# More idle transposes on TensorE, in more places, in a fused four-layer graph network kernel

## What was changed

Six more entries of `SPARE` (after each `mix`) make a bank count as unused in more stretches, up to a named step of the same slot; an entry is now skipped where that ending step has already been passed. `WARM` has three numbers changed (27 to 22, 5 to 12, 1 to 6) and 15 new places. The idle transposes go from 142 to 218: 81 more at 17 places, 5 fewer ahead of the first step. The order of all other steps stays as it was.

```diff
--- before.py
+++ after.py
@@ -427,11 +427,16 @@
     return [x for _, _, x in sorted(order)]
 
 
-WARM = {(SETUP, "aturn", 0): 27, (SETUP, "wturn", 0): 12, (0, "proj", 0): 8, (1, "pturn", 0): 23,
-        (SETUP, "wturn", 4): 13, (2, "pturn", 5): 3, (1, "down", 0): 3, (1, "spturn", 0): 5, (1, "score", 2): 1,
+WARM = {(SETUP, "aturn", 0): 22, (SETUP, "wturn", 0): 12, (0, "proj", 0): 8, (1, "pturn", 0): 23,
+        (SETUP, "wturn", 4): 13, (2, "pturn", 5): 3, (1, "down", 0): 3, (1, "spturn", 0): 12, (1, "score", 2): 6,
         (2, "score", 0): 2, (0, "score", 2): 4, (3, "score", 2): 1, (3, "spturn", 1): 16, (3, "spturn", 5): 10,
-        (3, "score", 7): 5, (0, "spturn", 7): 9}
-SPARE = {("turn", LN0): (1, 0, ("proj", 0)), ("turn", LN1): (0, 0, ("proj", 1)), ("turn", LN2): (1, 0, ("msg", 0)),
+        (3, "score", 7): 5, (0, "spturn", 7): 9, (2, "turn", 0): 5, (SETUP, "spread", 4): 3, (SETUP, "bvo", 0): 5,
+        (1, "pturn", 2): 8, (1, "dst", 4): 6, (2, "pturn", 4): 6, (3, "pturn", 1): 4, (3, "dst", 1): 1,
+        (0, "up", 0): 9, (1, "spturn", 3): 5, (3, "turn", 1): 2, (3, "proj", 5): 5, (2, "oturn", 0): 2,
+        (3, "spturn", 6): 4, (0, "spturn", 6): 4}
+SPARE = {("mix", 0): (1, 0, ("turn", LN1)), ("mix", 5): (1, 0, ("eturn", H1)), ("mix", 1): (1, 0, ("dst", 3)),
+         ("mix", 2): (0, 0, ("dst", 4)), ("mix", 3): (1, 0, ("mix", 4)), ("mix", 4): (0, 0, ("proj", 5)),
+         ("turn", LN0): (1, 0, ("proj", 0)), ("turn", LN1): (0, 0, ("proj", 1)), ("turn", LN2): (1, 0, ("msg", 0)),
          ("turn", LN3): (0, 0, ("q", 0)), ("dst", 0): (1, 0, ("pturn", 0)), ("dst", 5): (1, 0, ("pturn", 5)),
          ("eturn", H1): (0, 0, ("up", 0)), ("up", 0): (1, 0, ("down", 0)), ("down", 0): (0, 0, ("turn", LN2)),
          ("nbr", 0): (1, 0, ("turn", LN3)), ("smix", 0): (0, 3 * P, ("smix", H3 // 2 - 1)), ("wo", 0): (0, 0, None)}
@@ -449,7 +454,8 @@
         unused = {key: use for key, use in unused.items() if (use[0], use[3]) != x}
         if s != SETUP and step in SPARE:
             bank, col, end = SPARE[step]
-            unused[x] = s, bank, col, end
+            if (s, end) not in found:
+                unused[x] = s, bank, col, end
     return found
```

## The program it belongs to

```python
# x: (32, 256, 256) f32, adj: (256, 256) int32, symmetric
h = relu(layernorm(x)); x = x + L0(h)   # one-head graph attention (leaky 0.2, mask, softmax, mix)
h = relu(layernorm(x)); x = x + L1(h)   # four-head graph attention, elu, output attention, elu, FFN, layernorm
h = relu(layernorm(x)); x = x + L2(h)   # deg*(x Wi + b) + adj (x Wj)
h = relu(layernorm(x)); x = x + L3(h)   # 8-head masked attention with q, k, v, o projections
```

## Where the time went without the edit

| | before |
|---|---|
| median of 3 runs | 277.84 us (277.15 to 278.07) |
| profiled execution, its own time | 277.57 us |
| its span on the slowest core (core 3) | 275.8 us |
| spans of the 8 cores | 272.6 to 275.8 us |
| TensorE busy | 250.5 us (91%) |
| VectorE busy | 198.1 us (72%) |
| ScalarE busy | 186.1 us (67%) |
| GpSimd busy | 85.8 us (31%) |
| chain that ended last | PE 31%, DVE 29%, ACT 13%, issue 12% |

### One profiled run, no edit

The page is one execution under the profiler, slowest core; times in us unless marked ns, Lnnn a source line. Parts: engine busy times, 40 slices in busy tenths (PEclk is TensorE's granted clock), DMA queues, the critical chain, the costliest instruction groups (busy, mean ns, idle before and its releaser), DMA issues.

```text
span 275.8 us, 5476 instructions; the slowest of 8 cores (272.6 to 275.8 us)
## 1 busy us (share of the span) xinstructions
PE 250.5 (91%) x1778; PEld 216.0 (78%) x1778; DVE 198.1 (72%) x678; ACT 186.1 (67%) x487; POOL 85.8 (31%) x160
## 2 busy tenths in 40 slices
PE   7779989999789998999999889899798999989885
PEld 7668878888677796799897788798677987777663
DVE  1798983598889987896685757786777867755343
ACT  1487966775598868757746735454667889888880
POOL 2280141600325041242268543586433300000000
PEclk9999999999799999799999999999999999999999
DMA  6993000000000000000000000007680077241002
GB/s 171 281 297 94 1 2 1 0 4 0 0 0 1 2 1 2 1 0 2 0 0 2 1 0 2 0 1 152 130 179 2 0 166 171 66 99 40 1 2 76
DMA packets 10706, 13.48 MB, mean 49 GB/s; under 512 B 1169, under 2 KB 7350, under 8 KB 10678
## 3 DMA queue, kind: packets, MB, share of 16 engines
q1 hardware_dynamic: 10630, 13.12, 18.9%
q10 hardware_dynamic: 48, 0.01, 0.0%
HBM read 5.79 MB, written 1.05 MB: 25 GB/s over the span
## 4 chain that ended last, share of the span: by engine, by line
PE 31%; DVE 29%; ACT 13%; issue 12%; DVEq 5%; POOL 3%; DMA 2%; SPq 2%; POOLq 1%; ACTq 0%
DVE LG L1098 5%; DVE LG L1089 5%; PE bankA L1325 4%; PE bankB L1410 4%; PE bankB L1552 3%; PE bankB L1562 3%; ACT PLAIN L868 3%; PE bankB L1325 3%; PE bankA L1426 3%; DMA STACKS<-PARTS 2%; SPq L693 2%; DVE junk L960 2%; DVE EL L960 2%; PE bankB L1423 2%; ACT PR L882 2%
## 5 line engine op out<-in xcount | busy, mean ns | idle before, releaser
L768 POOL TENSOR_TENSOR STACKS<-EL,STACKS 128x256 fp32r<-128x256 f32 x24 | 19.2, 821 | 55.5 <-ACT STACKS L915 55.5
L868 ACT ACTIVATE PLAIN<-LG,NMX 128x256 f32<-128x256 f32 x48 | 23.9, 504 | 4.0 <-DVE NMX L1098 3.6
L1098 DVE CUSTOM_DVE_ANT_0 LG<-LG,LK 128x256 f32<-128x256 f32 x48 | 21.3, 484 | 4.3 <-ACT LK L860 3.3
L837 ACT ACTIVATE HN<-PLAIN,NMR,RS 128x256 f32<-128x256 f32 x32 | 17.5, 595 | 9.8 <-POOL NMR L737 9.7
L860 ACT ACTIVATE LK<-LG 128x512 f32<-128x512 f32 x24 | 15.1, 629 | 11.7 <-DVE LG L1089 11.7
L1410 PE MATMUL bankB<-ident,PR 128*128 128x128 f32 x128 | 18.8, 277 | 3.4 <-DVE SMX L1238 2.7
L732 POOL TENSOR_TENSOR NM<-zero,MV 128x2 f32<-128x2 f32 x20 | 4.1, 204 | 53.6 <-DVE MV L1058 53.6
L894 ACT ACTIVATE PT<-bankB 128x512 f32<-128x512 f32 x32 | 18.9, 593 | 2.1 <-PE bankB L1410 2.1
L1410 PEld LDWEIGHTS bankB<-ident,PR 128*128 128x128 f32 x128 | 14.0, 140 | 6.8 <-issue 5.0
L1423 PE MATMUL bankB<-PT,UNDER 128*128 128x256 f32 x64 | 17.7, 427 | 0.8 <-ACT PT L894 0.7
L1238 DVE CUSTOM_DVE_ANT_0 LG<-bankB,mask 128x256 f32<-128x256 f32 x32 | 12.2, 421 | 8.2 <-PE bankB L1513 8.2
(11 more groups left out here) (239 smaller groups left out, 814.1 us busy)
## 6 DMA issues: line engine op xcount, KB each, us to landing
STACKS<-PARTS SPq DMA_DIRECT2D x48, 128.0 KB, 2.5
PLAIN<-in_x SPq DMA_DIRECT2D x4, 256.0 KB, 6.0
UNDER<-in_L_gnn_W_heads SPq DMA_DIRECT2D x4, 256.0 KB, 7.4
UNDER<-in_L_gnn_W_out SPq DMA_DIRECT2D x1, 1024.0 KB, 10.4
out_dram<-UNDER SPq DMA_DIRECT2D x4, 256.0 KB, 2.2
UNDER<-in_L_gnn_W SPq DMA_DIRECT2D x1, 512.0 KB, 8.3
UNDER<-in_L_gnn_W SPq DMA_DIRECT2D x1, 256.0 KB, 3.9
LK<-in_adj SPq DMA_DIRECT2D x1, 256.0 KB, 5.5
```

The source lines that it names most:

```text
L768: ins = pool.tensor_tensor(EQ[s][:, c * H1 + e, :], EL[s][:, c, :], ER[s][:, e * K + c, :].bitcast(f32), ALU.subtract)
L837: ins = act.activation(HN[s][:, t, :], src[s][:, t, :], f, bias=NMR[s][:, t:t + 1], scale=RS[s][:, t:t + 1])
L868: ins = act.activation(PR[s][:, t, :], LG[s][:, t, :], ACT.Exp, bias=NMX[s][:, t:t + 1], scale=-1.0, accum_out=SUM[g % 2][s][:, t:t + 1])
L1098: ins = dve.tensor_tensor_reduce(out=LG[s][:, t, :], in0=LG[s][:, t, :], in1=LK[s][:, t, :], scale=-SLOPE[g], scalar=3.0e38, op0=ALU.add, ...
```

## On the chip

The edit hardly moved the run time (-0.34%).

| | before | after |
|---|---|---|
| median of 20 runs | 277.82 us | 277.12 us |
| ratio, 95% interval | | 0.9966 (0.9953 to 0.9979) |
| profiled execution, its own time | 277.57 us | 276.50 us |
| its span on the slowest core | 275.8 us (core 3) | 274.6 us (core 4) |
| spans of the 8 cores | 272.6 to 275.8 us | 272.6 to 274.6 us |

What follows compares the result with a forecast made beforehand. The prediction took TensorE's clock, falling after half-idle stretches, to cost the slowest core time. Its terms, -4.0 - 0.6 + 1.6 = -3.0 us, gave 274.8 us, with a range of 271.8 to 278.3.

Steps and rivals of the forecast that it cites:

- The clock falls, and filling the waits stops it: At 73 to 75 and 110 to 112 us TensorE's clock was 0.50 after half-idle stretches; idle transposes fill the waits.
- Each fall costs 2 us, so 4 us for both: If the dips at 73 and 110 us both go, the slowest core gains about 4 us, 2 us per dip.
- A third of the 9.8 us of fills overruns and costs 1.6 us: Of the 81 new transposes' 9.8 us, a third outlasts its waits, half of this on the chain: 1.6 us lost.
- Five transposes fewer at the start give 0.6 us: Ahead of the first step, five fewer of 27 transposes take off 0.6 us if the first loads are in.
- The strongest way to a slower kernel: Clock still falls around the dips, later attention-stage fills overrun: 3 us lost, 0.6 won, about 280.2 us; slower by over 0.3%: 0.14.

## Looking back

### Why the prediction was right in its direction and three times too large

The main cause of the measured 0.9 us gain: idle transposes in two waits of TensorE near 70 us keep its clock at 1.00 where it fell to 0.50 on about half of the cores at 72 us. In 28 executions of the kernel before on one chip, the cores with a mean clock of 0.988 or less, as both falls leave it, took 275.3 us in the mean (94 core spans), and those with 0.990 to 0.994, as one fall leaves it, 273.5 us (113). After the change 2 of 152 core spans had a clock of 0.988 or less. With only those 14 transposes added the kernel was 0.47% faster than before (0.9931 to 0.9975); with all the others and not those 14 it was at 0.9983 (0.9964 to 1.0002), no gain that can be told from zero.

Point by point:

- **The clock falls, and filling the waits stops it.** Right. On 4 of 8 profiled cores of the kernel before it fell at 72 us and on 7 near 108 us; after the change on none at either place, in two profiled executions. But other falls were left: two of the 8 cores profiled first had one near 15 us, and over 19 executions 28 of 152 core spans had a mean clock of 0.994 or less. These took 274.6 us in the mean, the others 273.35 us, and in 13 of the 19 executions one of them was the slowest core (in one of these level with another). Where those falls lay in the executions that were not profiled isn't known. The Trainium skill, page "TensorE: Matmul & The Clock Gate", section "Part 4: PE-mode transpose", says of transposes that they don't count as busy in the way matmuls do. Here 14 idle transposes were enough to keep the clock up on all 8 cores at 72 us, so the measurement decides against that for this kind.
- **Each fall costs 2 us, so 4 us for both.** This is the step that failed. The first cost 1.5 us on three cores and 2.3 on a fourth, read between two fixed instructions of VectorE (11.0 or 11.8 us in place of 9.51). The second cost 0.05 to 0.25 us: half clock was nearly free there, since little on the chain waited for that work. On core 3 before, ScalarE gave its result late and VectorE waited for it:

```profile
113.25 0.94 DVE L1098 CUSTOM_DVE_ANT_0 LG<-LG,LK 128x256 f32<-128x256 f32 x1
114.12 0.08 DVE L1098 DVE_READ_ACCUMULATOR2_ANT NMX<- 128x1 f32 x1
114.75 0.43 DVE L1145 TENSOR_SCALAR EL<-HN 128x512 f32<-128x512 f32 x1 [0.56 <-ACT HN L901]
```

  while on core 3 after, VectorE did not wait, but the same instruction took longer:

```profile
112.07 0.94 DVE L1104 CUSTOM_DVE_ANT_0 LG<-LG,LK 128x256 f32<-128x256 f32 x1
112.94 0.08 DVE L1104 DVE_READ_ACCUMULATOR2_ANT NMX<- 128x1 f32 x1
112.94 0.94 DVE L1151 TENSOR_SCALAR EL<-HN 128x512 f32<-128x512 f32 x1
```

  From the end of one group of instructions to the end of the next it is 114.20 to 115.18 us before and 113.02 to 113.88 us after, 0.98 against 0.86. The prediction priced both falls from the difference of two cores' spans, 3.2 us, although both cores had the second fall and they also differed by 1.1 us at their first loads (VectorE's first work on the weights ended at 9.25 us on one and 8.15 us on the other) and by 0.6 us near 190 us.
- **A third of the 9.8 us of fills overruns and costs 1.6 us.** Wrong: nothing that can be seen was lost. No stretch of VectorE's stream but the one with the late landing grew by more than 0.03 us in the mean.
- **Five transposes fewer at the start give 0.6 us.** Wrong, for its condition that the loads are in by then didn't hold. The transposes took 4.88 us in place of 5.97, but TensorE then waited for the load instead, as its first step after shows on core 4:

```profile
7.19 0.24 PE L1289 MATMUL bankA<-ident,LG 24*128 24x24 f32 x1 [0.71 <-DMA LG<-in_L_gnn_a_heads]
```

  VectorE's 28th instruction ended at 15.50 us before and 15.45 us after, in the mean of 8 cores.
- **Not in the sum at all: the reads of TensorE's instructions.** The stream is read in pieces of 16 KB through the DMA engines (14 before, 15 after), and 76 more matmuls move these reads in time. In the kernel after, one of them ran over the last transfer of head blocks (a DMA whose landing ScalarE waits for) on 3 of 8 cores (4 of 8 in a second profile), the transfer landed 3.4 to 4.0 instead of 2.4 to 2.6 us after its issue, and those cores lost 1.0 to 1.5 us. The slowest core of the profile was one of them. With 14 later fills taken out the read moved behind the landing on all 8 cores; the kernel then stood at 0.9913 (0.9894 to 0.9933) of before, and the whole change on the same chip at 0.9952 (0.9921 to 0.9983). The medians are 275.60 and 276.01 us. The two slowest of the 7 executions of the whole change (277.43 and 278.41 us) had a lowered clock on their slowest core, and without the 14 fills no slowest core had one, so not all of the difference between the ratios need be the read. The reads may have helped at 190 us: before, one came at 188.0 to 190.9 us among a slot's head transfers, and five of 8 cores were 0.4 to 0.65 us late there; after, it came near 179 us and no core was. That rests on the times of the reads in the traces and was not tried by itself: before, the three cores that were not late had a read there as well.

From the slowest core before to the slowest after, VectorE's stream adds these up as -1.55 us for the first fall, -0.2 for the second, -0.3 at the start, -0.6 at 190 us and +1.2 for the late landing, -1.4 in all; the profiled span fell by 1.2 us, and the median execution by less, 0.9 us by the ratio.

The strongest way to a slower kernel, waits still long enough for the clock to fall and overruns on top, didn't come about: the clock stayed up at both places and no overrun showed.

Three things stay open: why the same half-idle stretch lets the clock fall on some cores and not on others; what decides when a read comes on a core, since with five more matmuls at the start it still came early on 2 of 8 cores; and where the clock still fell in those executions of the changed kernel that were not profiled.

### What to carry to other kernels

Price a fall of TensorE's clock by what the engine next on the chain loses between two fixed instructions, core by core, and not by the difference of spans: here two alike falls cost 1.5 and 0.15 us. Look at the mean clock of the slowest core over all executions too, as one profile without a fall doesn't show that the falls are gone. Fill only the waits in front of falls that cost something; instructions that cost no time of their own still move the instruction reads of a long unrolled stream, and a 16 KB read over a transfer that someone waited for cost over 1 us here. When time appears at a DMA after a change that touches no DMA, look at the rows of the instruction queues.

### What the runs showed of the hardware that I had not expected

- An instruction read of 16 KB took 0.9 to 1.8 us, and a transfer under way with it landed late (3.2 to 4.0 us from issue in place of 2.4 to 2.6).
- The read near 241 us comes near, but not at, a fixed place in TensorE's stream: at the 1,576th or the 1,596th matmul on the cores of one execution, and anywhere from the 1,575th to the 1,617th on those of another execution of the same kernel.
- With the same instructions and waits, TensorE busy for 1.05 and 1.03 of 2 us, the granted clock then was 0.50 on one core and 1.00 on another of the same execution.
